# When the row maxima of a two-layer cross-attention kernel's second attention are taken, turned and sent

## The diff under test

- `max_items`: group c+1's maxima start in step SHIFT = 7 of group c, one in every step: 13 of them until step 19, and the last 7 in steps 0 to 6 of group c+1 itself. Only in group 2 of the last batch two are made in each of the steps 7 to 16.
- The maxima are joined, turned, copied and sent for two heads at a time: heads 0 and 1 of group c+1 in steps 16 and 17 of group c (needed in its step 20), heads 2 and 3 in steps 6 and 7 of group c+1 (needed in its step 10). So each group has two turns, copies and row DMAs. `max_turns` names them; the row of 8 rather than 16 partitions goes out each time.
- Projections: Q in steps 0 to 5 rather than 1 to 6, K in steps 8 to 13 rather than 7 to 11, KC in steps 14 and 15 rather than 12. In group 1 of a batch with a next one: Q in 0 to 2, K in 3 to 5, KC in 8, nT in 9, 11, 13, 15, nC in 18 (before: Q 1 to 5, K 6 to 10, KC 11, nT in 12, 13, 15, 18, nC in 19).
- SyncE's order: the rows of the turns are sent where they fall; k_parts now goes out behind the sums of the group's second head and directly before the row of step 17.
- Opening: 13 maxima rather than 20, the first ten before nV3's, with their turn (nR00) before it; the other 7 of group 0 are made in steps 0 to 6 of batch 0.

```diff
+SHIFT = 7
-def max_items(i):
-    return range(max(i - 2, 0) * 10 // 7, min(max(i - 1, 0) * 10 // 7, NSTEP)) if i < 16 else range(0)
+def max_items(c, i, last):
+    if last and c == G - 1:
+        return []
+    if i < SHIFT:
+        return [(c, NSTEP - SHIFT + i)]
+    if last and c == G - 2:
+        return [(c + 1, 2 * (i - SHIFT) + m) for m in range(2)] if i < TURN else []
+    return [(c + 1, i - SHIFT)]
+
+def max_turns(c, last):
+    if last and c == G - 1:
+        return {}
+    if last and c == G - 2:
+        return {SHIFT: (c, 1), (SHIFT + TURN) // 2: (c + 1, 0), TURN: (c + 1, 1)}
+    return {SHIFT: (c, 1), TURN: (c + 1, 0)}
...
-    spans = ((1, 5), (6, 5), (11, 1)) if turns else ((1, 6), (7, 5), (12, 1))
+    spans = ((0, 3), (3, 3), (8, 1)) if turns else ((0, 6), (8, 6), (14, 2))
...
-        plan += [(s0, 1, f"nT{k}") for k, s0 in enumerate((12, 13, 15, 18))] + [(19, 1, "nC")]
+        plan += [(s0, 1, f"nT{k}") for k, s0 in enumerate((9, 11, 13, 15))] + [(18, 1, "nC")]
...
 def first_max(t, part):
     at = 2 * t + part
-    return range((5 * at + 1) // 2, (5 * (at + 1) + 1) // 2)
+    if t == TT - 1:
+        return range(10 + 2 * part, min(12 + 2 * part, NSTEP - SHIFT))
+    return range((10 * at + 5) // 6, (10 * at + 15) // 6)
...
+                def max_row(c, pair):
+                    sp.dma_start(QS[ROWMAX:ROWMAX + 1, c % 2, 2 * pair:2 * pair + 2, :]
+                                 .rearrange("o j (q n) -> o (j q) n", n=P).bitcast(F32),
+                                 nT[:, c % 2, pair, :].bitcast(F32)).then_inc(maxed[c % 2][pair], 16)
...
+                        if SHIFT in turned:
+                            turned_row(SHIFT)
                         if ahead:
                             wait_apart(sp, (pb_free, at(0, b, USES, use1(f"{pre}Q{nc_}", last) + 1)))
                             parts(0, nb, nc_)
                         sums(HG * c)
+                        if (SHIFT + TURN) // 2 in turned:
+                            turned_row((SHIFT + TURN) // 2)
                         if ahead:
                             pair(0, (0,))
+                        sums(HG * c + 1)
+                        if ahead:
                             wait_apart(sp, (pb_free, at(0, b, USES, use1(f"{pre}KC{nc_}", last) + 1)))
                             parts(1, nb, nc_)
-                        sums(HG * c + 1)
-                        if not (last and c == G - 1):
-                            u = f"R{c + 1}" if c + 1 < G else "nR0"
-                            wait_apart(sp, (pb_free, at(0, b, USES, use1(u, last) + 1)))
-                            max_row(b if c + 1 < G else b + 1, (c + 1) % G)
+                        if TURN in turned:
+                            turned_row(TURN)
                         if ahead:
                             pair(0, (1,))
...
+                def max_join(nb, c, pair):
+                    dve.wait_ge(mm_free, at(0, nb, BSTEP, NSTEP * c + NSTEP // 2 * (pair + 1)))
+                    mine = slice(H // 2 * pair, H // 2 * (pair + 1))
+                    dve.tensor_tensor(nm[:, mine], nm_main[:, mine], nm_ctx[:, mine], ALU.min).then_inc(nm_ready, 1)
...
+                            for of, m in max_items(c, i, last):
+                                max_step(b + of // G, of % G, m)
+                            if i + 1 in turns:
+                                of, pair = turns[i + 1]
+                                max_join(b + of // G, of % G, pair)
                             lo_p(n - 1)
                             if i in at_step:
                                 lo(b, at_step[i], last)
+                            if i in turns:
+                                of, pair = turns[i]
+                                max_turned(b, turn_name(of, pair), b + of // G, of % G, pair, last)
...
-                        if i == 0:
-                            wait_apart(pe, (maxed[c % 2], at(0, b, 32, 16 * (c // 2 + 1))))
+                        if t == 0 and j % 2 == 0:
+                            wait_apart(pe, (maxed[c % 2][j // 2], at(0, b, 32, 16 * (c // 2 + 1))))
```

More of the change, by code:

```diff
@@ L107, in results @@
     for c in range(G):
-        turn = [(TURN + 0.5, 1, f"R{c + 1}")] if c + 1 < G else [] if last else [(TURN + 0.5, 1, "nR0")]
+        turn = [(i + 0.5, 1, turn_name(*of)) for i, of in max_turns(c, last).items()]
         out += [u for _, _, u in sorted(fillers(c, last) + turn)]
@@ L338, in program @@
         stacked = [[sem(f"stacked{i}_{j}") for j in range(2)] for i in range(2)]
-        maxed = [sem("maxed0"), sem("maxed1")]
+        maxed = [[sem(f"maxed{i}_{a}") for a in range(2)] for i in range(2)]
         mm_full = sem("mm_full")
@@ L648, in attention1 @@
                         stack(0, c, half, (1,) if c == 0 else (0, 1))
[L649 removed]
+                sp.wait_ge(pb_free, use1("nR00", first=True) + 1 + ONE)
                 max_row(0, 0)
@@ L1633, in batch @@
                         at_step = {s0 + n + 1: u for s0, n, u in fillers(c, last)}
-                        ahead = not (last and c == G - 1)
-                        nb, nc_ = (b, c + 1) if c + 1 < G else (b + 1, 0)
+                        turns = max_turns(c, last)
                         for i in range(NSTEP):
                             n = NSTEP * c + i
-                            if ahead:
-                                for m in max_items(i):
-                                    max_step(nb, nc_, m)
-                                if i == TURN - 1:
-                                    max_join(nb, nc_)
+                            for of, m in max_items(c, i, last):
[3 more added lines that the diff above has]
+                                max_join(b + of // G, of % G, pair)
                             lo_p(n - 1)
@@ L1645, in batch @@
                                 lo(b, at_step[i], last)
-                            if ahead and i == TURN:
-                                max_turned(b, f"R{nc_}" if c + 1 < G else "nR0", nb, nc_, last)
+                            if i in turns:
+                                of, pair = turns[i]
+                                max_turned(b, turn_name(of, pair), b + of // G, of % G, pair, last)
                             h, t = divmod(n - LAG - 2, TT + 1)
@@ L1705, in attention1 @@
                         dve.memset(VP[:, :, :, 2 * HD:VW].bitcast(F32), 1.0).then_inc(consts, 1)
-                for t in range(TT):
+                for t in range(TT - 1):
                     for i in first_max(t, 0):
@@ L1712, in attention1 @@
                         max_step(0, 0, i)
-                max_join(0, 0)
+                max_join(0, 0, 0)
+                lo(0, f"nV{TT - 2}", first=True)
+                max_turned(0, "nR00", 0, 0, 0, first=True)
+                for part in range(2):
+                    for i in first_max(TT - 1, part):
+                        max_step(0, 0, i)
                 lo(0, f"nV{TT - 1}", first=True)
-                max_turned(0, "nR0", 0, 0, first=True)
                 lo(0, f"nV{TT}", first=True)
@@ L2119, in batch @@
                                 project(b, u, part, n, last)
-                            if not ahead and i >= 17:
+                            if last and c == G - 1 and i >= 17:
                                 spread_inverse(i - 17)
-                            if ahead and i == TURN:
-                                max_turn(b, f"R{nc_}" if c + 1 < G else "nR0", nb, nc_, last)
+                            if i in turns:
+                                of, pair = turns[i]
+                                max_turn(b, turn_name(of, pair), b + of // G, of % G, pair, last)
                     values(BSTEP - 4)
@@ L2157, in attention1 @@
                 for t in range(TT):
+                    if t == TT - 1:
+                        max_turn(0, "nR00", 0, 0, 0, first=True)
                     for part in range(2):
@@ L2161, in attention1 @@
                         project(0, f"nV{t}", part, 2, first=True)
-                max_turn(0, "nR0", 0, 0, first=True)
                 project(0, f"nV{TT}", 0, 1, first=True)
```

32 lines of the change are left out of this document (17 added, 15 removed).

## The computation

```python
h  = jnp.concatenate([ctx, x], axis=1)             # 64 context rows and 512 tokens
q  = x @ q_w + q_b
kv = (h @ kv_w + kv_b).reshape(b, 576, 16, 32, 2)
attn = einsum('bkhd,bnhd->bhkn', q, k) / 32
attn = where(mask, attn, -inf)
attn = softmax(attn, axis=-1)
out  = einsum('bhkn,bnhd->bkhd', attn, v).reshape(b, 512, 512) @ out_w + out_b + x
out  = gelu(rmsnorm(out) @ mlp_w1 + b1) @ mlp_w2 + b2 + x
```

## The kernel as it stood

| what | us |
|---|---|
| median of three runs | 1783.35 |
| the profiled execution | 1778.49 |
| its span | 1776.7 |
| opening's maxima until the first score | 724.9 to 751.4 |
| attention 1, batches 0 to 3, first score to last | 751.4 to about 1372 |
| groups 0 to 3 and the tail of batch 1 | 31.3, 36.9, 31.3, 30.1, 34.6 |

### Its profile

The page is one execution under the profiler, slowest core; times in us unless marked ns, Lnnn a source line. Parts: engine busy times, 40 slices in busy tenths (PEclk is TensorE's granted clock), DMA queues, the critical chain, the costliest instruction groups (busy, mean ns, idle before and its releaser), DMA issues.

```text
span 1776.7 us, 23169 instructions
## 1 busy us (share of the span) xinstructions
PE 1605.4 (90%) x7017; PEld 1202.6 (68%) x7017; DVE 1003.3 (56%) x1625; ACT 688.9 (39%) x1243; POOL 544.1 (31%) x543
## 2 busy tenths in 40 slices
PE   5778787899999999798998999899988899999998
PEld 4667676667787787566666566566653677787886
DVE  4665656564333333487857776786788574333333
ACT  3533333341111112176737755773777432111111
POOL 3231236502122231343513432342358311303000
PEclk9888998999999999898999999999897999999999
DMA  5001104500010032522312322332221510101011
GB/s 185 1 33 54 45 28 138 207 13 31 18 30 18 24 133 83 183 77 96 100 59 97 113 67 85 91 101 63 99 88 48 192 52 16 33 12 36 0 48 47
DMA packets 60410, 126.18 MB, mean 71 GB/s; under 512 B 9989, under 2 KB 10378, under 8 KB 60322
## 3 DMA queue, kind: packets, MB, share of 16 engines
q1 hardware_dynamic: 53282, 102.13, 17.4%
q0 software_dynamic: 7040, 23.07, 4.1%
HBM read 90.25 MB, written 34.60 MB: 70 GB/s over the span
## 4 chain that ended last, share of the span: by engine, by line
PE 72%; DVE 13%; issue 7%; ACT 5%; DMA 1%; SPq 1%; POOL 1%; DVEq 0%; ACTq 0%; POOLq 0%
PE bank L2181 19%; PE bank L2193 18%; PE bank L2029 5%; DVE RA L1331 4%; PE bank L2025 3%; PE bank L2079 3%; DVE FA L1570 3%; PE bank L2064 3%; PE bank L2080 3%; PE bank L2088 3%; PE bank L2042 2%; PE bank L1827 2%; PE bank L1851 2%; PE bank L2046 2%; PE bank L1902 1%
## 5 line engine op out<-in xcount | busy, mean ns | idle before, releaser
L2193 PE MATMUL bank<-W,RA 128*128 128x512 f32 x1536 | 378.1, 397 | 6.0 <-DVE RA L1331 5.6
L2181 PE MATMUL bank<-RA,W 128*128 (+1 forms) x1536 | 374.8, 396 | 2.9 <-issue 2.4
L2193 PEld LDWEIGHTS bank<-W,RA 128*128 128x128 f32 x1536 | 286.2, 188 | 77.6 <-DVE RA L1331 10.0
L2181 PEld LDWEIGHTS bank<-RA,W 128*128 128x128 f32 x1536 | 286.9, 188 | 75.1 <-issue 6.1
L894 POOL TENSOR_TENSOR RA<-FA,RA 128x512 fp32r<-128x512 f32 (+1 forms) x160 | 216.6, 1358 | 373.0 <-ACT FA L1157 372.7
L1223 ACT ACTIVATE FA<-bank,cols 128x512 f32<-128x512 f32 x128 | 88.2, 689 | 540.8 <-PE bank L2181 540.7
L1331 DVE TENSOR_TENSOR RA<-FA,RA 128x512 fp32r<-128x512 f32 (+1 forms) x292 | 260.8, 893 | 33.2 <-ACT FA L1157 25.9
L1729 DVE CAST RA<-FA 128x512 fp32r<-128x512 f32 x128 | 62.8, 490 | 357.3 <-ACT FA L1223 357.3
L1156 ACT ACTIVATE RA<-bank 128x512 fp32r<-128x512 f32 (+1 forms) x320 | 193.3, 604 | 165.0 <-PE bank L2064 162.7
L1570 DVE TENSOR_REDUCE FA<-bank 128x1 f32<-128x512 f32 x256 | 168.9, 685 | 63.4 <-PE bank L2042 62.5
L1157 ACT ACTIVATE FA<-bank 128x512 f32<-128x512 f32 (+1 forms) x320 | 192.7, 602 | 0.0
(11 more groups left out here) (154 smaller groups left out, 1810.2 us busy)
## 6 DMA issues: line engine op xcount, KB each, us to landing
RA<-k_parts SPq DMA_DIRECT2D x96, 144.0 KB
FA<-after_layer SPq DMA_DIRECT2D x12, 1024.0 KB, 5.9
RA<-q_parts SPq DMA_DIRECT2D x96, 128.0 KB
k_parts<-FA SPq DMA_DIRECT2D x16, 576.0 KB, 2.8
after_att<-FA SPq DMA_DIRECT2D x32, 256.0 KB, 2.1
q_parts<-FA SPq DMA_DIRECT2D x16, 512.0 KB, 2.7
raw<-in_L_xattn_mlp_w_dram POOLq DMA_DIRECT2D x32, 256.0 KB, 3.4
RA<-after_att SPq DMA_DIRECT2D x10, 512.0 KB, 7.1
```

What stands on the lines that cost most here:

```text
L2181: op = pe.matmul(bank[FC1_BANK[i]][:, :], W[:, slot, a, k, i * P:(i + 1) * P], yT_[:, ds(b * (2 * KT * S) + (d * KT + k) * S, S)], start=( ...
L2193: op = pe.matmul(bank[4 + t][:, :], gs[:, a, i, t * P:(t + 1) * P], W[:, slot + 1, d, i, :], start=(i == 0 and a == 0 and d == 0), stop=(i ...
```

## A guess before measuring

TensorE was taken as the bound, with gains only from its waits: 24.1 us saved across opening, groups and last batch, less 6 for clock falls, gives 18; from the profiled 1778.49 that is 1760.5, from the median 1765, range 1750 to 1783.

## On the chip

New time over old: 0.987, so faster.

The changed kernel takes 1757.07 us (median of four runs, 1752.77 to 1764.97), the kernel before 1783.15 on the same occasion; the ratio is 0.987 (95% interval 0.985 to 0.989). The forecast was 1765, faster, within 1750 to 1783. The runs of the changed kernel lie further apart than those of the kernel before (1780.07 to 1785.82), and their order is that of the mean granted clock: 0.962, 0.960, 0.957, 0.951 for 1752.8, 1754.6, 1759.5, 1765.0. The profiled execution is the slowest of them, with a span of 1763.2.

The account below looks back on a forecast made before the run.

Parts of the forecast that it names:

- The row of step 17: Heads 0 and 1, steps 17 to 20: row lands late behind k_parts; wait 1.85 us in 8 places, bounds 0.3 to 3.9.
- The row of step 7: Heads 2 and 3, steps 7 to 10: wait 0.3 us in each of 15 groups, bounds nothing to 1.2.
- VectorE as what is late next: Plain steps 6, 7 and 16 to 19: VectorE falls behind by up to 1 us, mostly covered; 0.3 us a group.
- Plain groups: Groups without input turns: crowded-step waits go; gains 0.7 us in group 2, 0.8 in group 0, 1.2 in group 3.
- Group 1: Batches 0 to 2: bank and stacked-key waits go, smaller waits replace them; gain 2.5 us, batch 0 2.5 more by clock.
- The opening: Before the first score: fewer maxima per values tile save 4.5 us, bounds 2 to 5.
- The clock: Falls of 3.6 us (1.4 lost) at four or five of eleven group ends where the row is waited for: +6 us.
- The last batch: Groups 0 and 1 gain 1.0 and 1.5 us, group 2 loses 1 through 27 maxima, group 3 stays.
- the forecast's own sign of being wrong: Step 0 waits below 0.5 or above 2.5 us; reductions over 1 us a group; last batch's group 2 over 33.
- The rival that the row is in time: VectorE without lag, row past k_parts: wait 0.3 us in 8 places, no clock fall; 1747 us, chance 0.15.
- The rival of the falling clock: Late row drops the clock at eleven group ends, 4.5 us an end at seven of them; 1790 us, chance 0.14.
- VectorE as the bound: VectorE's work leaves plain groups without gain; opening, group 1 and batch 0 clock give 12.5 us; 1771 us, chance 0.25.

Follow-up runs that it names:

- the first execution: The changed kernel unaltered, its first profiled execution, the slowest of four runs; span 1763.2 us.
- the second: The changed kernel unaltered, profiled a second time; span 1750.4 us.
- e11: Changed kernel plus eight overwritten products ahead of the waiting scores at step 0 of groups 1 and 3 (last batch: group 1 alone); 1748.30 us, ratio 0.981.
- e5: Changed kernel with one maximum a step through groups 2 and 3 of the last batch and the next stage's norm from step 13, not 4; 1759.33 us, ratio 0.986.
- e8: Changed kernel with step 17's row sent ahead of k_parts and the scores of steps 0 and 10 behind the step's other products; 1726.79 us, ratio 0.970.
- e1: Changed kernel with SyncE sending step 17's row of maxima ahead of k_parts, where both fall together; 1740.63 us, ratio 0.977.
- e3: Changed kernel with the scores of steps 0 (groups 1 to 3) and 10 made last in their step; 1733.63 us, ratio 0.972.

## Review

### Why the prediction was right, point by point

- *The sign, the mechanism and the size.* 26 us less against 18 forecast, inside the range. The gains came from TensorE's waits beside two maxima a step, from group 1 and from the opening, and the new wait stands where it was put. The waits of L2046 for a reduction are gone from the trace after. That the sum came out so near is in part luck: without the last batch and the new falls of the clock the forecast saved 23 and these traces some 36, and those two then took back more than was put down for them.
- *The row of step 17.* Right in each leg, counted from the step's score at 836.50:

| us | copy | k_parts issued | row used | steps 17 to 19 | wait |
|---|---|---|---|---|---|
| forecast | 2.1 | 2.3 | 5.3 | 3.45 | 1.85 |
| measured | 2.02 | 2.35 | 5.39 | 3.37 | 2.03 |

The copy comes about 2.0 after the score in all eight places, so VectorE is as late there as was put. The one place of 2.9 had no term. The Trainium skill, "DMA: Bandwidth & Descriptors", section "Queues, rings and completion order", says that on each DMA engine the descriptors of one issuing engine's ring are taken in order. The traces agree: 3.04 and 3.02 from the large transfer's issue with the row behind it, 1.96 from the row's own with it in front. No run sent the row from another engine, so order in the ring is not told apart from two transfers that share the DMA engines.
- *The row of step 7.* Forecast 0.3 in 15 places, measured nothing in the first execution and 0.47 once in the second. Steps 7 to 9 were put right (4.35; the trace has 4.4 to 4.6 outside group 1); the copy was put 2.4 after the score and comes at 2.1, so the row is there in time. That is 4.5 of the 8 us by which the forecast was short.
- *VectorE as what is late next.* Right at the copy of step 17, too dark elsewhere: in plain groups no wait of TensorE for a reduction is left in the trace. A difference cost 1.06 in the kernel before and costs 0.76 now, as the view by line and shape says for the changed kernel; VectorE's busy time in a plain group went from 26.56 to 23.4.

```profile
L1365 DVE TENSOR_TENSOR RA<-FA,RA 128x512 fp32r<-128x512 f32 x128 | 97.2, 760 | 1.1 <-ACT FA L1191 0.9
```

- *Plain groups.* Group 0: 31.3 to 30.1, forecast 0.8 less, got 1.2. Group 2 at full clock: 31.25 to 30.4, forecast 0.7, got 0.9. Its waits sum to 2.1 before and 2.2 after, since the row's took the place of the others; what fell is the rest, 29.1 to 28.2, and 28.2 was the forecast's work of a group. So the filling of the empty steps paid, as it said. Group 3 with tail 64.6 to 62.3 at full clock: forecast 1.2, got 2.3.
- *Group 1.* 36.9 to 32.0, forecast 2.5, got 4.9. But the 36.9 had 3.4 us at half rate in it and the 32.0 has none, which is about 1.5 of the 4.9. The rest is waits: of the 2.1 put in place of the two of the earlier trace rows, there are 0.46 ahead of nC and 0.59 for ScalarE at the seam:

```profile
1130.25 0.43 PE L2049 MATMUL bank<-ident,FA 64*128 64x64 f32 x4 [0.46 <-DVE RA L1365]
...
1132.36 0.47 PE L2104 MATMUL bank<-RA 98*128 98x512 f32 x1 [0.59 <-ACT FA L1191]
```

- *The opening.* From the first maximum to the first score 26.5 before, 20.7 and 21.4 after: 5.1 to 5.8 less, 4.5 forecast.

```profile
727.49 1.19 PE L2081 MATMUL bank<-RA 97*128 97x512 f32 x2 [7.01 <-issue]
...
748.18 0.40 PE L2104 MATMUL bank<-RA 98*128 98x512 f32 x1
```

- *The clock.* Right in kind, too small in number. A short fall cost 1.6 (33.5 for 32.0, group 1), 1.4 forecast; but by the table, each group beside itself at full clock, the falls up to group 1 of the last batch took some 16 us in the first execution and 8 in the second, 6 forecast. e11 got 8.7 back by keeping TensorE busy. It is also what goes with the changed kernel's spread of 12 to 15 us.
- *The last batch.* The mis-sized term. Forecast 1.5 gained; measured: groups 0 and 1 together 65.5 to 60.9 and 59.3, groups 2 and 3 61.7 to 68.8 and 67.7. So the loss in the latter is 6 to 7, not 1, and the forecast's own sign of being wrong, group 2 over 33, came about (34.3 and 33.3). So did, in one place of eight, its other one, a wait at step 0 above 2.5 (2.9). VectorE's 27 maxima in group 2 were there (29.35 busy for 24.80), and e5, with one maximum a step and the later norm, takes 5 of the us away; the clock was not in the term: it is at 0.82 and 0.73 in these two groups against 0.89 and 0.78 before. How much of the 3.4 us of group 3, whose own work did not change, is clock alone was not tried by itself.
- *Behind attention 1.* The forecast put nothing there. From the last score to the end it is 404.8 before and 408.4 and 407.5 after, some 3 us given back; the cause is open.

The rival that the row is in time (1747) did not come, but e8 made it so and reached 1727, 30 us less: more than its price of 12, and e11 shows that clock goes with the wait. e1 and e3, with part of the wait left, reached 1741 and 1734. The rival of the falling clock had the mechanism and nearly its number of places, but not its size: the clock fell behind seven of the eight waits in the first execution and behind five in the second, but a fall took 1.4 to 2.9 us where it can be read, against 4.5 an end. VectorE as the bound is out: plain groups did get shorter, and its busy time in them is 23.4.

### What to carry to other kernels

A small transfer on which the first engine waits belongs ahead of the large one that becomes ready in the same instant: swapping the two issues was worth 16 us here, more than half of what the whole change had brought. Where the arrival can't be made sooner, let the in-order engine do the rest of its step first and the waiting product last; and price a wait of TensorE by what follows it at half clock as well, for a wait of 2.0 cost up to 2.9 more. Spreading work evenly pays by removing the waits of the crowded steps, so look at what the newly even schedule lines up at one point. And count a chain from the right step's score: the copy that looked on time from step 18's was 0.9 late from step 17's.

### What was not expected of the hardware

- Products that only keep TensorE busy made the kernel faster: 56 more of them, 8.7 us less (e11).
- VectorE's difference of two SBUF tiles took 1.06 us in the mean before and 0.76 after, the same instruction on the same shapes, while GpSimd's own went from 1.37 to 1.51. The mean is one of two kinds: 57 of VectorE's 128 took under 0.7 before and 109 after, 47 took over 1.2 before and 8 after. Before, those beside none of GpSimd's took 0.69. That the two collide is argued from this, not tried; being at work together is not enough for it, since of the 65 that overlap GpSimd's for 30 to 70% after the change the mean is only 0.83.
- The issue of a row of 8 partitions takes SyncE 0.73 us, that of 16 partitions took 0.56, though it moves half the bytes. Why is open.
